# A graph-attention kernel on one core: neighbour lists shared by four tiles, twelve slots instead of sixteen, own rows added by VectorE, and the low half of ELU in PSUM

## The diff under test

- Four tiles (a quad, two pairs) share five lists of extras, `QUAD_LISTS = 2 * CHUNKS + 1`. The first pair of a quad gathers lists 0 to 2, the second lists 3 and 4 and reads list 2 again. With the two direct gathers of each pair that is nine gathers for two pairs. So that inner tiles can share a list from both ends, stage one works tiles in the order 0, 1, 3, 2 of each quad (`tile_of`), with one more small product and another form of one step for odd tiles.
- A row keeps 12 slots instead of 16 behind the search, so EXTRA goes from 15 to 11 and CAND from 17 to 13 in every operation on slots of stage two.
- VectorE weighs only the gathered direct row of each tile (512 elements instead of 1024), and then adds the own row, times its weight, by eight operations of 64 columns. TensorE sums one row through the identity, not two.
- The low half of ELU is written to a PSUM bank of one buffer and not to two SBUF buffers; its Exp has one SBUF buffer. The direct weights move to another PSUM bank.

```diff
+RINGE = 3
+RINGQ = 2
-SLOTS = 16
+FOUND = 16
+SLOTS = 12
-LOWS = 2
+QUAD = 4
+QUAD_LISTS = 2 * CHUNKS + 1
...
+        def tile_of(t):
+
+            return t if t % QUAD < 2 else t ^ 1
...
-                step(nc.vector.tensor_copy(beyond[r][:, EXTRA:EXTRA + 1], p_edge[:, FIRST_AT:FIRST_AT + 1]), 1)
+                if inner(t):
+
+                    step(nc.vector.tensor_scalar(first, p_edge[:, FIRST_AT + 1:FIRST_AT + 2], float(P),
+                                                 p_edge[:, FIRST_AT:FIRST_AT + 1], ALU.max, ALU.add), 1)
+                else:
+                    step(nc.vector.tensor_copy(first, p_edge[:, FIRST_AT:FIRST_AT + 1]), 1)
...
-        E = [of_big(EDGES, ROW) for _ in range(RING2)]
+        E = [of_big(QUAD_LISTS, ROW) for _ in range(RINGE)]
+        W = of_big(EDGES, D)
...
-        low = [of_big(2, D) for _ in range(LOWS)]
+        exp_low = of_big(2, D)
+        low = p_pack[:].rearrange("p (a d) -> p a d", a=2)
...
-                to = [G[r][:, a, j, :] for a in range(2) for j in range(1, ROWS)] + [E[r][:, m, :] for m in range(EDGES)]
...
+                for a in range(2):
+                    ask(r, a, G[r][:, a, 1, :])
+                for n, m in enumerate(range(QUAD_LISTS)[new_lists(r)]):
+                    ask(r, 2 * DIRECT + n, E_of(k, r)[:, m, :])
...
-                pe.wait_ge(direct_weighed, t + 1)
+                pe.wait_ge(direct_weighed, (t + 1) * (1 + 2 * HEADS))
...
-                for j in range(ROWS):
-                    nc.tensor.matmul(both, ident[:], G[r][:, :, j, 0:D], start=(j == 0), stop=False)
+                nc.tensor.matmul(both, ident[:], G[r][:, :, 1, 0:D], start=True, stop=False)
...
-                if t >= LOWS:
-
-                    wait_alone(act, res_ready, t - LOWS + 1)
-                flat = low[t % LOWS].rearrange("p a d -> p (a d)")
+                flat = exp_low.rearrange("p a d -> p (a d)")
...
-                nc.scalar.activation(flat, flat, ACT.Relu, bias=1.0, scale=-1.0).then_inc(low_step, 1)
+                if t >= 1:
+
+                    wait_alone(act, res_ready, t)
+                nc.scalar.activation(p_pack[:], flat, ACT.Relu, bias=1.0, scale=-1.0).then_inc(low_step, 1)
...
-                dve.wait_ge(mix_step, (pair_no(k, r) + 1) * MIX)
-                rows_by_head = G[r][:, :, :, 0:D].rearrange("p a j d -> p (a j) d").rearrange("p n (h k) -> p n h k", h=HEADS)
...
+                t = pair_no(k, r)
+                dve.wait_ge(mix_step, (t + 1) * MIX)
+                rows_by_head = G[r][:, :, 1, 0:D].rearrange("p a (h k) -> p a h k", h=HEADS)
+                w = direct_w[r][:, :, 1].rearrange("p a (h o) -> p a h o", o=1).broadcast_to([P, 2, HEADS, DK])
                 nc.vector.tensor_tensor(rows_by_head, rows_by_head, w, ALU.mult).then_inc(direct_weighed, 1)
+
+            def add_own(k, r):
+                dve.wait_ge(direct_weighed, pair_no(k, r) * (1 + 2 * HEADS) + 1)
+                for a in range(2):
+                    for h in range(HEADS):
+                        of_head = slice(h * DK, (h + 1) * DK)
+                        nc.vector.scalar_tensor_tensor(G[r][:, a, 1, of_head], G[r][:, a, 0, of_head],
+                                                       direct_w[r][:, a, 0, h:h + 1], G[r][:, a, 1, of_head],
+                                                       ALU.mult, ALU.add).then_inc(direct_weighed, 1)
...
-                nc.vector.tensor_tensor(res[r], res[r], low[t % LOWS], ALU.subtract).then_inc(res_ready, 1)
-
-            run_pairs(dve, (place, 0), (sum_exps, 1), (score_direct, 0), (invert, 1), (add_x, 3), (weights, 1), (weigh_direct, 1),
+                nc.vector.tensor_tensor(res[r], res[r], low, ALU.subtract).then_inc(res_ready, 1)
+
+            run_pairs(dve, (place, 0), (sum_exps, 1), (score_direct, 0), (invert, 1), (add_x, 3), (weights, 1), (weigh_direct, 1), (add_own, 1),
                 (take_low, 3), (score_extra, 0), (select, 1), (mask, 0), (collapse, 1), (leaky, 0),
                 (weigh_extra, 1), (highest, 0), (shift, 0))
```

More of the change, by code:

```diff
@@ L57, in preln_gnn_gat_kernel @@
     assert BLOCKS_IN == 16 and 2 * HALF == N
-    PAIR = 2 * SLOTS
+    PAIR = 2 * FOUND
     SORTED = PAIR
-    KEYS = SORTED + SLOTS
-    THIRD, FULL = SLOTS, 2 * SLOTS
+    KEYS = SORTED + FOUND
+    KEPT = SORTED + SLOTS
+    THIRD, FULL = FOUND, 2 * FOUND
     MARKS = FULL + 2
     PAIRS = TILES // 2
+    QUADS = TILES // QUAD
     STAGING = HALVES * HALF + 2560
@@ L122, in preln_gnn_gat_kernel @@
         pack_w = sb("pack_w", [P, BLOCKS_IN, P], F8)
-        offset_base = sb("offset_base", [P, SLOTS])
+        offset_base = sb("offset_base", [P, FOUND])
         rown = sb("rown", [P, TILES])
@@ L128, in preln_gnn_gat_kernel @@
         vsum = sb("w_neigh_sums", [P, D])
-        places_row = sb("places_row", [P, 3 * P])
-        places = [places_row[:, (1 - i) * P:(3 - i) * P] for i in range(2)]
-        mcol = places_row[:, P:2 * P]
+        places_row = sb("places_row", [P, 5 * P])
+        places = [places_row[:, b * P:(b + 2) * P] for b in (2, 3, 0, 1)]
+        mcol = places_row[:, 2 * P:3 * P]
         earlier = sb("earlier", [P, P])
         flat_stat = stat0[0:1].rearrange("p a b -> p (a b)")
-        tile_no, listed, listed2, order, spilled = (flat_stat[:, i * TILES:i * TILES + n]
-                                                    for i, n in enumerate((TILES, TILES, TILES, TILES, PAIRS)))
+        tile_no, listed, listed2, order, counted, spilled = (flat_stat[:, i * TILES:i * TILES + n]
+                                                    for i, n in enumerate((TILES, TILES, TILES, TILES, TILES, PAIRS)))
         dense_tile = sb("dense_tile", [1, TILES], I32)
@@ L138, in preln_gnn_gat_kernel @@
         dense_count = sb("dense_count", [1, 1], I32)
-        slot_at = [sb(f"slot_at{i}", [P, CHUNKS, EXTRA]) for i in range(2)]
-        extra_ids = sb("extra_ids", [P, PAIRS, 2 * CHUNKS - 1])
-        onehot_all = sb("onehot_all", [P, PAIRS, 2 * CHUNKS - 1, EXTRA])
+        slot_at = [sb(f"slot_at{i}", [P, CHUNKS, EXTRA]) for i in range(QUAD)]
+        extra_ids = sb("extra_ids", [P, QUADS, QUAD_LISTS])
+        onehot_all = sb("onehot_all", [P, QUADS, QUAD_LISTS, EXTRA])
         maps_all = sb("maps_all", [P, TILES, 2 * CHUNKS * P], U8)
@@ L145, in preln_gnn_gat_kernel @@
         flags_all = sb("flags_all", [P, TILES])
-        found = ring("found", [P, SLOTS], U32)
-        tops = ring("tops", [P, SLOTS])
+        found = ring("found", [P, FOUND], U32)
+        tops = ring("tops", [P, FOUND])
         bits = ring("bits", [P, PAIR], I32)
-        left = ring("left", [P, SLOTS])
-        offset = ring("offset", [P, SLOTS])
+        left = ring("left", [P, FOUND])
+        offset = ring("offset", [P, FOUND])
         keys = ring("keys", [P, KEYS])
@@ L242, in preln_gnn_gat_kernel, with inner @@
         num, later_round, run = steps(RING, TILES)
+        def tile_of(t):
+            return t if t % QUAD < 2 else t ^ 1
+        def inner(t):
+            return t % 2 == 1
         def x_tile(k, r):
-            return X[:, bass.ds(num(k, r), 1), :].rearrange("p a d -> p (a d)")
+            return X[:, tile_of(num(k, r)), :]
         def sync_fill_lists(sp):
@@ L272, in gpsimd_fill_lists, with count @@
                            allow_small_or_imprecise_dtypes=True).then_inc(pool_consts, 1)
[L273 to L285, removed]
+            def count(out, pattern, base, each):
+                nc.gpsimd.iota(out, pattern, base=base, channel_multiplier=each,
+                               allow_small_or_imprecise_dtypes=True).then_inc(pool_consts, 1)
+            count(places_row[:, 2 * P:5 * P], [[1, 3 * P]], 0, 0)
+            count(places_row[:, P:2 * P], [[1, P]], P, 0)
+            count(places_row[:, 0:P], [[-1, P]], 3 * P - 1, 0)
+            count(slot_at[0][:], [[P, CHUNKS], [-1, EXTRA]], 0, 1)
+            count(slot_at[1][:], [[P, CHUNKS], [-1, EXTRA]], P, 1)
+            count(slot_at[2][:, 0, :], [[-1, EXTRA]], 3 * P - 1, -1)
+            count(slot_at[2][:, 1, :], [[-1, EXTRA]], P, 1)
+            count(slot_at[3][:], [[-P, CHUNKS], [-1, EXTRA]], P, 1)
+            pool.wait_ge(pool_consts, 10)
             nc.gpsimd.affine_select(out=ident[:], in_=ident[:], compare_op=ALU.not_equal, fill=1.0,
@@ L289, in gpsimd_fill_lists @@
             nc.gpsimd.memset(earlier[:], 1.0).then_inc(pool_consts, 1)
-            pool.wait_ge(pool_consts, 9)
+            pool.wait_ge(pool_consts, 12)
             nc.gpsimd.affine_select(out=earlier[:], in_=earlier[:], compare_op=ALU.is_gt, fill=0.0,
@@ L325, in vector_fill_lists @@
             nc.vector.memset(ones[:], 1.0).then_inc(consts, 1)
-            dve.wait_ge(pool_consts, 10)
+            dve.wait_ge(pool_consts, 13)
             for i in range(BLOCKS_IN):
@@ L429, in name_extras @@
                 wait_alone(dve, spread_ready, t + 1)
-                pair, side = t // 2, t % 2
+                quad, side = tile_of(t) // QUAD, tile_of(t) % QUAD
```

(122 more changed lines are left out.)

34 lines of the change are left out of this document (17 added, 17 removed).

## The program it belongs to

```python
h = jnp.maximum(_layernorm(x, axis=-1), 0.0)
x = x + relu(h @ w_self.T + (adj @ h[:, 0])[:, None] * w_neigh.sum(1)[None, :])
h = jnp.maximum(_layernorm(x, axis=-1), 0.0)
# attention, 4 heads of 64, mask = adj + eye > 0
Wh = (h @ W).reshape(n, 4, 64)
sl = jnp.einsum('nhd,hd->nh', Wh, a_l); sr = jnp.einsum('nhd,hd->nh', Wh, a_r)
e = leaky_relu(sl[:, :, None] + sr.T[None, :, :], 0.2)
alpha = softmax(where(mask[:, None, :], e, -inf), axis=2)
x = x + elu(einsum('nhm,mhd->nhd', alpha, Wh).reshape(n, 256))
```

## Baseline

| what | us |
|---|---|
| measured, median of 3 runs (lowest to highest) | 976.91 (970.14 to 978.44) |
| span of the profiled execution | 966.0 |
| busy in it: TensorE products / VectorE / ScalarE / GpSimd | 721.0 / 728.1 / 344.3 / 361.2 |

### Profiler output for the unedited kernel

How to read it: one execution, slowest core, us unless ns; L and a number is a source line. 1 busy time by engine, 2 the same in 40 slices (tenths; PEclk the granted TensorE clock), 3 DMA queues, 4 the chain that set the end, 5 groups by cost and what they waited for, 6 DMA issues and landing times.

```text
span 966.0 us, 14091 instructions
## 1 busy us (share of the span) xinstructions
PE 721.0 (75%) x3473; PEld 464.1 (48%) x3474; DVE 728.1 (75%) x2968; ACT 344.3 (36%) x1225; POOL 361.2 (37%) x430
## 2 busy tenths in 40 slices
PE   1268878767877787777788687777872888888886
PEld 1024545444544554454455454445551656655654
DVE  6666777766777677677667677766763899999997
ACT  1022343333334334334333333433343334433442
POOL 0023233223223223322322232233234777777770
PEclk9988998998989899999879999898986899999999
DMA  9999999999999999999999999999703466666552
GB/s 296 408 424 419 418 421 425 420 423 423 418 423 423 421 421 423 420 402 414 423 399 418 416 401 417 398 423 407 310 21 107 122 172 161 167 166 171 162 162 67
DMA packets 68467, 321.98 MB, mean 333 GB/s; under 512 B 13743, under 2 KB 47628, under 8 KB 52000
## 3 DMA queue, kind: packets, MB, share of 16 engines
q1 hardware_dynamic: 44160, 293.88, 74.9%
q0 software_dynamic: 13824, 17.44, 7.7%
q10 hardware_dynamic: 10400, 9.74, 3.1%
HBM read 308.25 MB, written 17.07 MB: 337 GB/s over the span
## 4 chain that ended last, share of the span: by engine, by line
DMA 60%; DVE 18%; PE 12%; issue 6%; SPq 2%; ACT 1%; POOL 0%; ACTq 0%; POOLq 0%; DVEq 0%
DMA big<-in_adj_dram 59%; PE p_pack L694 9%; DVE big L1112 3%; DVE big L1128 2%; SPq L252 2%; DVE big L1121 2%; DVE p_cnt L1106 1%; DVE big L1079 1%; DMA x_rows<-in_x_dram 1%; ACT big L1014 1%; DVE big L1071 1%; DVE big L1075 1%; DVE big L1102 1%; DVE big L1063 1%; DVE big L1087 1%
## 5 line engine op out<-in xcount | busy, mean ns | idle before, releaser
L694 PE MATMUL p_pack<-big,pack_w 128*128 128x512 fp8e5 x1024 | 291.7, 433 | 148.0 <-DMA big<-in_adj_dram 136.0
L305 POOL DMA_INDIRECT h0g<-h_table,nbr x192 | 192.1, 1001 | 473.8 <-ACT nbr L542 371.0
L694 PEld LDWEIGHTS p_pack<-big,pack_w 128*128 128x128 fp8e5 x1024 | 100.5, 104 | 288.1 <-issue 201.9
L939 POOL DMA_INDIRECT big<-row_table,lists x160 | 159.6, 998 | 63.2 <-issue 40.2
L376 DVE MAX8 tops<-p_pack 128x8 f32<-128x256 f32 x128 | 48.9, 423 | 129.7 <-PE p_pack L694 129.5
L510 ACT ACTIVATE nbr<-keys 128x1 uint32<-128x1 f32 x64 | 13.0, 203 | 350.6 <-DVE keys L411 350.6
L657 PE MATMUL p_u<-wselfT,big 128*128 128x256 f32 x256 | 70.9, 402 | 0.0
L681 PE MATMUL p_row<-w_gat_and_heads,big 128*128 128x264 f32 x256 | 68.1, 389 | 0.6 <-ACT rows L586 0.6
L570 ACT ACTIVATE big<-x_rows,nm,rs 128x256 f32<-128x256 f32 x64 | 38.4, 600 | 62.1 <-DVE nm L482 61.6
L989 PE MATMUL p_u<-big 128*128 128x256 f32 x192 | 48.0, 393 | 14.0 <-DVE big L1112 14.0
L1014 ACT ACTIVATE big<-big 128x136 f32<-128x136 f32 x32 | 10.1, 316 | 132.6 <-DVE big L1075 132.6
(11 more groups left out here) (152 smaller groups left out, 1396.5 us busy)
## 6 DMA issues: line engine op xcount, KB each, us to landing
big<-in_adj_dram SPq DMA_DIRECT2D x128, 2048.0 KB, 18.2
row_table<-rows ACTq DMA_DIRECT2D x64, 132.0 KB, 9.5
big<-row_table SPq DMA_DIRECT2D x32, 264.0 KB, 2.9
x_rows<-in_x_dram SPq DMA_DIRECT2D x8, 1024.0 KB, 12.9
out_dram<-big SPq DMA_DIRECT2D x32, 256.0 KB, 2.7
h0g<-h_table,nbr POOLq DMA_INDIRECT x192, 6.2
big<-row_table,lists POOLq DMA_INDIRECT x160, 3.0
big<-in_L_gnn_w_self_dram ACTq DMA_DIRECT2D x1, 256.0 KB, 5.1
```

What stands on the lines that cost most here:

```text
L305: nc.gpsimd.indirect_dma_start(out=h0g[r][:, j:j + 1], out_offset=None, in_=h0_dram[:, :], in_offset=bass.IndirectOffsetOnAxis(ap=nbr[r][: ...
L694: last = nc.tensor.matmul(p_pack[:], pack_w[:, block_no, :], low_bytes(n % HALVES)[:, i, :], start=(block_no == 0), stop=(block_no == BLOC ...
L939: nc.gpsimd.indirect_dma_start(out=dst, out_offset=None, in_=row_dram[:, :], in_offset=bass.IndirectOffsetOnAxis(ap=lists[r][:, n:n + 1], ...
```

## Timing with the edit

Slower: a run takes 3.1% more time than it did.

| | before | after |
|---|---|---|
| median, us (lowest to highest) | 973.52 (969.72 to 978.44) | 1002.91 (1002.5 to 1003.17) |
| ratio, with 95% interval | | 1.0309 (1.0265 to 1.0352) |
| span of the profiled execution | 966.0 | 1001.4 |
| busy in it: TensorE products / VectorE / ScalarE / GpSimd | 721.0 / 728.1 / 344.3 / 361.2 | 746.1 / 749.7 / 342.7 / 346.2 |

The change made the kernel 3.1% slower. Of before's eleven timed runs, those beside the experiments included, four took 969.5 to 970.4 us and seven 976.7 to 978.9 us, for a reason that no trace here shows, so a difference from before is uncertain by some microseconds where one from the changed kernel (1002.5 to 1003.2 us) is not.

The account below looks back on a forecast made before the run. VectorE's sum was to bound stage two: 0.78 us more for weighing and adding, 0.37 less from twelve slots, so 0.41 a pair, about 13 us over 31 periods, less 1 or 2 us given back: 988 us, between 974 and 1001.

Parts of the forecast that it names:

- weighing and adding: VectorE, each pair of stage two: predicted 0.72 + 1.2 = 1.92 us, 0.78 more than the one weighing before.
- VectorE's sum: Stage two: VectorE's operations for one pair were to decide the pace, with a period of 6.93 us, 0.41 more.
- the loads of adj: Stage one: it hangs on these loads, which stay as they are.
- GpSimd with nine gathers for two pairs: Stage two: 4.5 gathers a pair, 5.9 us where five took 6.5, so GpSimd no longer sets the pace.
- its single ELU buffer: ScalarE in the ELU waits for the pair before's subtraction, predicted done well ahead of the next exponentials; no size given.
- what placing the scores saves: Stage two: the saving in placing scores was predicted to be hidden behind the exponentials; no size given.
- an add was taken as 0.15 us: VectorE, stage two: one 64-column add of the own row, bounded between 0.13 and 0.17 us; eight take 1.2 us.
- slots and lists: VectorE, stage two: the twelve slots were to take some 350 columns off the other operations, 0.37 us a pair.
- TensorE set aside: Stage two: TensorE, busy 44 of 50 us, and ScalarE, 20 of 50, were said not to be what ends it.
- The way to the other side: VectorE's adds at 0.067 us each: weighing and adding 1.25 us, period 6.26 us, kernel ending at 968 us.

## Review

### Why the prediction was wrong

**The main cause.** The kernel became 3.1% slower, 1002.91 us against 973.52, because VectorE, which sets the pace of the second stage, now adds the own rows by eight small operations a pair. That costs it 1.20 us more a pair directly, and it lets TensorE's clock fall in part of the pairs. With the own rows put back on TensorE, and the rest of the change kept, the kernel took 954.27 us, 48.7 us less than the changed one. In the profiles:

| term | us a pair | us in all |
|---|---|---|
| weighing and adding, 1.14 to 2.34 | +1.20 | +37.2 |
| all other operations of VectorE, with twelve slots and shared lists | -0.49 | -15.2 |
| periods beyond VectorE's sum: 12.2 us after, 1.5 before | +0.35 | +10.7 |
| the 31 periods together, 203.3 to 236.0 | +1.05 | +32.7 |
| from the last direct weighing to the end, 11.6 to 14.1 | | +2.6 |
| ahead of the first direct weighing | | +0.1 |

Together that is the 35.4 us by which the profiled spans differ. VectorE's sum is taken as 6.51 us a pair before and as 7.22 us after, the period when TensorE runs at full clock. The 12.2 us beyond it come with the low clock: with one useless product a pair given to TensorE they were 0.7 us; the 1.5 us before are waits in the first two periods. Behind the last weighing the eight adds come once more, and at the low clock the last eight products that sum the weighed extras (the edge products) took 3.52 us instead of 1.99.

**Right: the direction, and what sets the pace.** It was said that the loads of adj still set stage one, that GpSimd with nine gathers for two pairs no longer sets the pace of stage two, and that VectorE's sum decides there. The first gather of stage two came at 736.88 us against 735.25. With the own rows back on TensorE the period was 6.02 us, which is 7.22 - 1.20, VectorE's sum; ten gathers at 1.30 us each would have held it at 6.5 us. ScalarE's waits for its single ELU buffer did not set the pace either: the kernel with the own rows back has the same buffer. VectorE waited 3.2 us in all for the exponentials, 0.4 before, which agrees with the forecast's remark that what placing the scores saves is hidden behind them.

**Wrong, the size of one term: an add was taken as 0.15 us and takes 0.20.** The estimate came from operations of 16 and of 120 columns, 0.08 and 0.23 us from start to start, and bounded a 64-column add between 0.13 and 0.17 us. Neither read a scalar for each partition. Eight adds took 1.61 us where 1.2 was said, so weighing and adding took 2.34 us and not 1.92: 0.42 us a pair, 13 us in all. Putting the scalar in SBUF left the kernel at 1003.27 us with 1.57 us for eight adds, so its place in PSUM is not the reason. Rows of stage one before point to the scalar being read for each partition at all: an operation of the same kind with 256 columns lasts 0.484 us with such a scalar and 0.424 us with a constant, and one of 64 columns 0.225 us with a constant where an add lasts 0.284. Eight times 0.06 us is about the missing 0.42 us, but no run changed this alone. The 0.49 us that slots and lists gave, where 0.37 was expected, took 4 us back. The Trainium skill (VectorE: DVE Perf Modes, the section on the TRN2 errata) says that the engine pays a fixed extra cost for each instruction, so many small tiles pay it many times. The trace agrees: 512 columns in eight adds held VectorE for 1.61 us, and 512 columns in one subtraction, another operation, for 0.59 us.

**Wrong, TensorE set aside: "TensorE and ScalarE are not what ends it".** That was read from TensorE's busy 44 us of 50 before, and taken to hold with less work on it, so the sum had no term for waits behind TensorE. But with a product less, and a longer pair, TensorE idled before the edge products for 0.92 to 1.35 us in pairs at full clock, where it had been 0.63, and in most of them another 0.75 to 0.81 us before the identity product. Its granted clock then went between 1.00 and 0.50, 2.4 and 1.2 GHz; over 850 to 900 us it was 0.74. At 0.50 the eight edge products took 3.78 us instead of 1.99, the products of the next pair came late, and in seven of the 31 pairs a period of 7.22 us became 8.0 or 8.95 us. That this costs time, and is not the shadow of idleness, was shown by giving TensorE one useless product a pair: the clock came back to 0.95 to 0.97, every period from the third on to 7.19 to 7.30 us, and the kernel to 988.86 us, 14.0 us less with the same work on VectorE. The Trainium skill (TensorE: Matmul & The Clock Gate, the section on psum-queue depth-cycling) describes a kernel whose array idles briefly between groups of products and whose clock then goes back and forth between its two levels; the trace shows the same.

**The sum.** The forecast was 988 us, at most 1001, and 0.41 us more a pair. VectorE alone gave 0.71 more, and the waits made it 1.05 and lengthened the end. The mis-sized add alone would have left the time within the range, as the 988.86 us with the useless product shows; the fallen clock took it out. That this run lies on the forecast is luck. Its profiled span, 986.6 us, is 20.6 us above before's 966.0, where 11 us more than before were forecast; the median of before that the forecast started from, 976.91 us, lay about 9 us above the profiled execution, and VectorE's sum came out 0.30 us a pair, 9 us in all, larger than was said.

**The way to the other side** was adds at little more than their columns, 0.067 us each, and an end at 968 us. They took three times that, and no run with them came near it. A faster kernel did lie in the change, at 954.27 us, but without the adds.

### What to carry to other kernels

Before work is moved off TensorE onto the engine that sets the pace, price it there as instructions, not as columns: eight operations of 64 columns cost 1.61 us where TensorE's extra product cost the pace nothing, since it ran in time in which TensorE would have waited anyway. And look at the granted clock and at TensorE's gaps before taking work from it: an engine with slack can become the one that is waited for when it is given less to do. When a bundle of edits loses, run it without the one that adds to the busiest engine: here the other edits were worth about 2% (0.9795; 1.4% between the profiled spans) and the adds hid them.

### What was not expected of the hardware

- One 512-column product a pair, of no use, made the kernel 14.0 us faster. With idle gaps ahead of TensorE's groups of 0.77 and 0.49 us a pair the clock stayed at 0.95 to 0.97; with gaps of up to 0.77 and 1.35 us it was 0.74 over 850 to 900 us.
- The drop repeats: with the adds alone in the kernel before, one period of 9.1 to 9.2 us came in every sixth pair, the others from the third on lay between 7.64 and 7.99 us.
- A `scalar_tensor_tensor` of 64 columns with a scalar for each partition holds VectorE for 0.20 us, with the scalar in PSUM or in SBUF. An ordinary operation of 88 columns just ahead of it held it for 0.16 us. How much of the 0.20 us is the read of the scalar was not settled by a run; rows of the same kind differ by 0.06 us with and without it.
